# Splitting the expert weights into 16-bit halves in the first graph pass

## What was changed

GpSimd makes both halves of all 64 pieces. It loads a piece of 128x512 into the upper half of the buffer `xc` (three pieces in turn), writes the high half, scales the piece in place, subtracts, and stores both halves in DRAM scratch, all with its own DMA queue. One piece follows each of the 26 mask loads of pass 1; the other 38 stand between the spreading of the second and of the third inverse. The third normalisation, which writes the upper half of `xc`, waits for all stores. The finished halves are loaded once for each expert where the 32-bit weights were loaded; ScalarE, VectorE and GpSimd no longer split anything later, and TensorE waits for the loads.

```diff
+        def w_source(n):
+
+            e, g = n // WG % E, n % WG
+            if n < E * WG:
+                k, f = g * GRAN // FF, g * GRAN % FF
+                return w1[e, k * P:(k + 1) * P, f:f + GRAN].rearrange("p (t f) -> p t f", f=F), w1_dram[e, :, g, :]
+            return w2[e, 2 * g * P:2 * (g + 1) * P, :].rearrange("(t p) f -> p t f", p=P), w2_dram[e, :, g, :]
+
+        def w_halves(n):
+
+            raw_w = xc[:, 0, HALF + n % WRING * GRAN:HALF + (n % WRING + 1) * GRAN].rearrange("p (t f) -> p t f", f=F)
+            both_w = xc[:, 1, HALF + n % WRING * GRAN:HALF + (n % WRING + 1) * GRAN].bitcast(F16)
+            if n < E * WG:
+                parts = both_w.rearrange("p (a t f) -> p a t f", a=2, f=F)
+                return raw_w, both_w, parts[:, 0, :, :], parts[:, 1, :, :]
+            parts = both_w.rearrange("p (t a f) -> p t a f", a=2, f=F)
+            return raw_w, both_w, parts[:, :, 0, :], parts[:, :, 1, :]
...
-                dst = w1p[:, e * WG + 1:(e + 1) * WG + 1, :].rearrange("p g c -> p (g c)").bitcast(F32)
-                sp.dma_start(dst.rearrange("p (k f) -> p k f", k=KT), w1[e].rearrange("(k p) f -> p k f", p=P)).then_inc(w1_staged[e], 16)
+                sp.dma_start(w1p[:, e * WG:(e + 1) * WG, :], w1_dram[e]).then_inc(w1_loaded, 16)
...
+            for i in range(WRING):
+                sp.wait_ge(w_kept[i], 16 * len(range(i, PIECES, WRING)))
             load_w1(0)
...
-                dst = w2p[:, e * WG:(e + 1) * WG, :].rearrange("p g c -> p (g c)").bitcast(F32)
-                sp.dma_start(dst.rearrange("p (t f) -> p t f", t=FT), w2[e].rearrange("(t p) f -> p t f", p=P)).then_inc(w2_staged[e], 16)
+                sp.dma_start(w2p[:, e * WG + 1:(e + 1) * WG + 1, :], w2_dram[e]).then_inc(w2_loaded, 16)
...
             spread_inverse(pool, 0)
+            def load_raw(n):
+
+                if n >= WRING:
+                    pool.wait_ge(w_split, n - WRING + 1)
+                pool.dma_start(w_halves(n)[0], w_source(n)[0]).then_inc(w_raw[n % WRING], 16)
+
+            def split_weights(n):
+
+                raw_w, both_w, high, low = w_halves(n)
+                if n + 2 < PIECES:
+                    load_raw(n + 2)
+                pool.wait_ge(w_raw[n % WRING], 16 * (n // WRING + 1))
+                if n >= WRING:
+                    pool.wait_ge(w_kept[n % WRING], 16 * (n // WRING))
+                nc.gpsimd.tensor_scalar(high, raw_w, W_SCALE, None, ALU.mult).then_inc(w_high, 1)
+                nc.gpsimd.tensor_scalar(raw_w, raw_w, W_SCALE, None, ALU.mult).then_inc(w_high, 1)
+                pool.wait_ge(w_high, 2 * n + 2)
+                nc.gpsimd.tensor_tensor(low, raw_w, high, ALU.subtract).then_inc(w_split, 1)
+                pool.wait_ge(w_split, n + 1)
+                pool.dma_start(w_source(n)[1], both_w).then_inc(w_kept[n % WRING], 16)
+
+            pool.wait_ge(xw_stored, 64)
+            load_raw(0)
+            load_raw(1)
             for t in range(T):
                 pool.wait_ge(masked, T + t + 1)
                 pool.wait_ge(mask_loaded[t % 2], 16 * (KEPT + t // 2))
                 load_mask(t, 1, mask_loaded[t % 2])
+                split_weights(t)
             spread_inverse(pool, 1)
+            for n in range(T, PIECES):
+                split_weights(n)
             spread_inverse(pool, 2)
             for r in range(KEPT):
...
-            for k in range(W2_EARLY, E * WG):
-                src, high, low = w_piece(w2p, k)
-                pool.wait_ge(w2_high, k + 1)
-                nc.gpsimd.tensor_tensor(low, src, high, ALU.subtract).then_inc(w2_low, 1)
...
             second_attention()
-            for k in range(WG):
-                w1_high_half(k)
-            pieces = WG
             for n, (which, m, b) in enumerate(decoder):
                 elu_parts(UNITS + n, m, b, None if which == 1 else DMB)
...
-                if which == 2:
-                    w1_high_half(pieces)
-                    pieces += 1
...
-            for k in range(E * WG - WG - UNITS):
-                w1_high_half(WG + UNITS + k)
-                if k < W2_EARLY:
-                    w2_high_half(k, W_SCALE)
             act.wait_ge(gate_in, 1)
             nc.scalar.activation(gate[:, 1, :], gate[:, 0, :], ACT.Exp).then_inc(gate_exp, 1)
-            scale_w2(W2_EARLY)
-            for k in range(W2_EARLY, E * WG):
-                if k + 1 < E * WG:
-                    scale_w2(k + 1)
-                act.wait_ge(w2_scaled, k + 1 - W2_EARLY)
-                w2_high_half(k, 1.0)
...
+                if half:
+                    for i in range(WRING):
+                        dve.wait_ge(w_kept[i], 16 * len(range(i, PIECES, WRING)))
                 for h in range(2):
...
                 collect(PASSES - 1)
-                for k in range(WG):
-                    w1_low_half(k)
...
-            for k in range(E * WG - WG - UNITS):
-                w1_low_half(WG + UNITS + k)
-                if k < W2_EARLY:
-                    src, high, low = w_piece(w2p, k)
-                    dve.wait_ge(w2_high, k + 1)
-                    nc.vector.scalar_tensor_tensor(low, src, W_SCALE, high, ALU.mult, ALU.subtract).then_inc(w2_low, 1)
...
-            pe.wait_ge(w1_low, E * WG)
-            pe.wait_ge(w2_low, E * WG)
+            pe.wait_ge(w1_loaded, 16 * E)
+            pe.wait_ge(w2_loaded, 16 * E)
```

More of the change, by code:

```diff
@@ L48 @@
 FIRST = 2
-W2_EARLY = 12
+PIECES = 2 * E * WG
+WRING = 3
 PACKED = XRING + 2
@@ L80, in build @@
     e_dram = nc.dram_tensor("e_scratch", [PASSES * KEPT, P, NP], F32, kind="Internal").ap()
+    w1_dram = nc.dram_tensor("w1_scratch", [E, P, WG, 2 * GRAN], F16, kind="Internal").ap()
+    w2_dram = nc.dram_tensor("w2_scratch", [E, P, WG, 2 * GRAN], F16, kind="Internal").ap()
     inv_dram = nc.dram_tensor("inv_scratch", [PASSES, 2, HALF], F32, kind="Internal").ap()
@@ L237, in build @@
         out_written = sem("out_written")
[L238 to L244, removed]
+        w_raw = [sem(f"w_raw{i}") for i in range(WRING)]
+        w_high = sem("w_high")
+        w_split = sem("w_split")
+        w_kept = [sem(f"w_kept{i}") for i in range(WRING)]
+        w1_loaded = sem("w1_loaded")
+        w2_loaded = sem("w2_loaded")
         b1_scaled = sem("b1_scaled")
@@ L664, in bn_sqrt @@
                 nc.scalar.activation(bnsc[:, :, 0], bnsc[:, :, 0], ACT.Sqrt).then_inc(std_ready, 1)
[L666 to L684, removed]
             def elu_parts(n, m, b, bias):
@@ L911, in batch_norm @@
                                                 bnsc[:, k, 2:3], bnsc[:, k, 3:4], ALU.mult, ALU.add).then_inc(bn_applied, 1)
[L913 to L917, removed]
             def elu_sum(n, m, b):
@@ L949, in _ @@
             dve.wait_ge(xc_ready, 2 * PASSES + NB * PASSES)
-            pieces, unit = WG, None
+            unit = None
             for n, (which, m, b) in enumerate(decoder):
                 summed = elu_sum(UNITS + n, m, b)
-                if which == 2:
-                    w1_low_half(pieces)
-                    pieces += 1
                 if unit:
```

## The computation

```python
def reference(x, adj, ...):                    # x 3327x256, adj 3327x3327 (about 1% ones)
    x = x + _L0_gnn_ref(_layernorm(x), adj, adj, ...)
    x = x + _L0_ffn_ref(_layernorm(x)[None], ...)[0]
    return x

def _L0_gnn_ref(X, local_pattern, long_range_pattern, W, V, ...):   # 4 heads of 64
    Xw = jnp.einsum('hnd,hde->hne', Xh, W)
    f1 = jnp.einsum('hnd,hd->hn', Xw, V[:, 0, :, 0])
    f2 = jnp.einsum('hnd,hd->hn', Xw, V[:, 1, :, 0])
    sig = jax.nn.sigmoid(f1[:, :, None] + f2[:, None, :])
    att = masked_softmax(sig)                  # both patterns are adj
    Xa = jnp.einsum('hij,hjd->hid', att, Xw)
    Xn = _batchnorm(Xc, enc_bn_gamma, enc_bn_beta)
    emb = _mlp_block(Xn, enc_mlp_W, ...)       # batchnorm(elu(x @ Wm.T + bm) + x)
    Y = jnp.einsum('hij,hjd->hid', att, Yh)
    Y = jnp.einsum('hnd,hed->hne', Y, W)
    Yc = jax.nn.elu(Yc)
    return _mlp_block(Yc, dec_mlp_W, ...)

def _L0_ffn_ref(x, Wg, bg, W1, b1, W2, b2):    # 8 experts, W1 256x1024, W2 1024x256
    probs = jax.nn.softmax(xt @ Wg + bg, axis=-1)
    top_p, top_i = jax.lax.top_k(probs, 2)     # then normalised to sum 1
    h = jax.nn.relu(jnp.einsum('td,edf->etf', xt, W1) + b1[:, None, :])
    y = jnp.einsum('etf,efd->etd', h, W2) + b2[:, None, :]
    out = jnp.einsum('te,etd->td', combine, y)
```

## The kernel as it stood

| | before |
|---|---|
| median of 3 runs | 1714.66 us |
| lowest and highest | 1706.52 and 1715.05 us |
| profiled execution | 1704.76 us, span 1703.0 us |
| TensorE busy (matmul) | 1433.2 us, 84% |
| ScalarE busy | 1180.8 us, 69% |
| VectorE busy | 1033.8 us, 61% |
| GpSimd busy | 271.7 us, 16% |
| HBM read and written | 210.11 and 110.35 MB |
| mean granted TensorE clock | 0.933 |

### One profiled run, no edit

The page is one execution under the profiler, slowest core; times in us unless marked ns, Lnnn a source line. Parts: engine busy times, 40 slices in busy tenths (PEclk is TensorE's granted clock), DMA queues, the critical chain, the costliest instruction groups (busy, mean ns, idle before and its releaser), DMA issues.

```text
span 1703.0 us, 23264 instructions
## 1 busy us (share of the span) xinstructions
PE 1433.2 (84%) x8001; PEld 831.7 (49%) x8002; DVE 1033.8 (61%) x1120; ACT 1180.8 (69%) x912; POOL 271.7 (16%) x240
## 2 busy tenths in 40 slices
PE   2659999998999899853998989976627999999996
PEld 1335545554555455432333333333526776777774
DVE  4456666767676775583565656669986454454543
ACT  2399999999999999545999999955551222222221
POOL 2100001110000000000000000000042455545543
PEclk9779999999999999976999999998757999999998
DMA  9964437996644386527889898870730222222221
GB/s 153 162 166 173 173 135 240 220 205 146 225 161 171 132 206 166 142 99 252 312 303 343 305 337 302 313 266 31 266 99 23 39 37 42 41 40 39 42 42 23
DMA packets 140353, 279.86 MB, mean 164 GB/s; under 512 B 75161, under 2 KB 119961, under 8 KB 126973
## 3 DMA queue, kind: packets, MB, share of 16 engines
q1 hardware_dynamic: 118738, 247.06, 40.9%
q0 software_dynamic: 21552, 31.96, 15.4%
HBM read 210.11 MB, written 110.35 MB: 188 GB/s over the span
## 4 chain that ended last, share of the span: by engine, by line
PE 39%; ACT 34%; DVE 11%; DMA 10%; issue 4%; SPq 2%; POOL 0%; DVEq 0%; ACTq 0%; POOLq 0%
ACT ring L615 17%; ACT ring L609 16%; PE ps L1169 14%; PE ps L1306 10%; PE ps L1318 9%; DMA mask<-in_adj_t 4%; DMA stage<-xw_scratch 2%; PE ps L1194 2%; DMA xw_scratch<-xc 1%; DVE ring L811 1%; DVE bnst L894 1%; DVE ring L923 1%; PE ps L1258 1%; DMA w1p<-in_w 1%; SPq L444 1%
## 5 line engine op out<-in xcount | busy, mean ns | idle before, releaser
L811 DVE TENSOR_TENSOR ring<-ring,mask 128x3328 f32<-128x3328 f32 x156 | 564.7, 3624 | 368.6 <-ACT ring L615 368.6
L1169 PE MATMUL ps<-ring,stage 128*128 128x416 f32 x1664 | 594.7, 520 | 50.7 <-DMA stage<-xw_scratch 32.4
L609 ACT ACTIVATE ring<-f1b,f2h 128x1664 f32<-128x1664 f32 x312 | 505.9, 1667 | 38.7 <-PE ps L1194 20.3
L1169 PEld LDWEIGHTS ps<-ring,stage 128*128 128x128 f32 x1664 | 319.9, 193 | 325.0 <-issue 297.8
L615 ACT ACTIVATE ring<-ring 128x3328 f32<-128x3328 f32 x156 | 461.8, 2960 | 0.1
L1194 PE MATMUL ps<-ring,stage 128*64 128x416 f32 x1664 | 304.1, 519 | 39.5 <-DMA stage<-xw_scratch 30.9
L1318 PE MATMUL ps<-w2p,hp 128*128 x944 | 303.1, 326 | 0.8 <-DVE hp L1093 0.8
L1306 PE MATMUL ps<-xtp,w1p 128*128 128x128 f16 x2832 | 290.9, 221 | 10.1 <-issue 3.4
L1306 PEld LDWEIGHTS ps<-xtp,w1p 128*128 x2832 | 229.5, 98 | 77.9 <-issue 21.1
L1194 PEld LDWEIGHTS ps<-ring,stage 128*64 128x64 f32 x1664 | 120.5, 138 | 222.6 <-issue 183.7
L752 ACT ACTIVATE ysb<-ps,gate_of 128x256 f32<-128x256 f32 x59 | 27.9, 473 | 246.9 <-PE ps L1318 232.9
(11 more groups left out here) (154 smaller groups left out, 877.0 us busy)
## 6 DMA issues: line engine op xcount, KB each, us to landing
e_scratch<-ring SPq DMA_DIRECT2D x52, 1664.0 KB, 6.0
ring<-e_scratch SPq DMA_DIRECT2D x52, 1664.0 KB, 7.5
mask<-in_adj_t POOLq DMA_DIRECT2D x65, 208.0 KB, 7.3
f1b<-f_scratch SPq DMA_DIRECT2D x8, 1664.0 KB, 10.8
stage<-xw_scratch SPq DMA_DIRECT2D x208, 64.0 KB, 2.9
w1p<-in_w SPq DMA_DIRECT2D x8, 1024.0 KB, 14.4
w2p<-in_w SPq DMA_DIRECT2D x8, 1024.0 KB, 9.8
raw<-inv_scratch SPq DMA_DIRECT2D x8, 416.0 KB, 15.0
```

The lines of the kernel that those rows point to most:

```text
L609: nc.scalar.activation(slot[:, h * HALF:(h + 1) * HALF], f1b[:, gp % 2, h, :], ACT.Tanh, bias=f2h[:, t * H + (gp % 2) * 2 + h:t * H + (gp ...
L811: nc.vector.tensor_tensor(slot.rearrange("p (h n) -> p h n", h=2), slot.rearrange("p (h n) -> p h n", h=2), mask[:, t:t + 1, :].to_broadca ...
L1169: mm = nc.tensor.matmul(ps[:, h * NB + b, 0:BLK], stage[:, s, h * D:h * D + P], first_slot(g)[:, h * HALF + b * BLK:h * HALF + (b + 1) * BLK],
```

## Timing with the edit

Run time went up by 10.7%.

| | before | changed |
|---|---|---|
| median | 1711.07 us (4 runs) | 1894.08 us (4 runs) |
| lowest and highest | 1706.52 and 1715.05 us | 1891.3 and 1894.26 us |
| ratio to before | | 1.1075, 95% interval 1.1051 to 1.1098 |
| span of the profiled execution | 1703.0 us | 1892.1 us |
| GpSimd busy | 271.7 us | 716.5 us |

The account below looks back on a forecast made before the run. GpSimd's pieces, squeezed into gaps of VectorE's mask product, were to delay the denominators: 1715 - 32 + 55 (15 + 52 less about 12 won back) = 1738 us, taken slightly lower as 1732 us, range 1675 to 1790 us.

Parts of the forecast that it names:

- The gain late in the kernel: Decoder and routing, with the weights no longer split there: 14 + 10 + 8 = 32 us saved.
- a wait for the first weight load: Before the decoder: VectorE waits 14.36 us for the first weight load, all of which goes, counted as 14 us.
- the rest of the decoder: Eight decoder blocks, each with two low halves of 0.60 us on its chain: about 10 us saved.
- The routing without GpSimd's subtractions: Some ten small VectorE operations on the chain, 1.30 us beside GpSimd's subtractions in place of 0.35: 8 us saved.
- The exclusion between GpSimd's reads and the mask product: Passes 1 and 2: if the two exclude each other, GpSimd computes only in the 2.39 us gap of each 6.01 us step.
- GpSimd computes only in the gap: Passes 1 and 2: GpSimd works on pieces only in the 2.39 us per step that the 3.62 us mask product leaves free.
- the scaling at 0.6 us: Each of a piece's two GpSimd scalings at 512 columns, estimated at 0.6 us from a 128x128 cast of 0.29 us.
- one piece fills one gap: Passes 1 and 2: one subtraction of 1.17 us and two scalings fill one gap, so 6 us a piece.
- a delay of about 15 us: Pass 1: its 26 pieces sit between mask loads and delay the second denominators by about 15 us.
- 52 us: Third denominators: about 14 pieces left, running alone at about 3.7 us, make VectorE stand still for 52 us.
- GpSimd moves the denominators only after its pieces: Third denominators, wanted by VectorE at 589.8 us: GpSimd moves them only after its last piece.
- The strongest rival, 1686 us: Mask product does not delay GpSimd: 3.7 us a piece, 38 pieces end near 590 us, 1686 us; faster side 0.36.

## Afterwards

### Why the prediction was right in direction and wrong in size

Forecast were 1732 us with a range of 1675 to 1790 us, slower being the likelier side (0.55); 1894.08 us were measured, 104 us above the range.

The main cause: all 64 pieces (loading, splitting and storing 128x512 weights) have to pass GpSimd before the third normalisation, and a piece takes it 5.9 us alone and 12.0 us, two full steps of the graph passes, beside VectorE's mask product. At the moments when VectorE needed the second and the third denominators, 13 and 25 whole pieces were still ahead of their moves in GpSimd's program, and VectorE stood still for 85.1 and 149.9 us. With the arithmetic of the pieces left out and all their DMA kept, the kernel took 1680.45 us; with memsets that take as long as a piece alone but read nothing, 1773.78 us; the real change took 1894.08 us (one run for the memsets, four for each of the others). That is -30 us for the late part (decoder and routing without the old splitting), +93 us for GpSimd's own time and +120 us for the exclusion, that is for GpSimd's reading operations waiting while the mask product runs, against 1710.8 us before.

- **The gain late in the kernel, forecast at 32 us: right in its sum, with luck, since its terms were off and cancelled.** Measured were 30.3 us. The prediction took 14 us for a wait for the first weight load. That row is the time a load was on its way, the second one, issued at 1124.02 us and landed at 1138.4 us; VectorE worked through most of it and was idle for 2.47 us just before the low half that needed it. The first unit of the decoder came 8.6 us earlier, and the rest of the decoder, forecast at 10 us, gained 7.9 us. The routing without GpSimd's subtractions fell by 13.7 us and not by 8 us. The gate's logits took 2.0 us more.
- **The exclusion between GpSimd's reads and the mask product: right, except that GpSimd computes only in the gap.** It was read off small VectorE operations that lasted until a GpSimd subtraction ended (1.30 us in place of 0.35). The reverse holds for the large product: GpSimd's subtraction takes 1.15 us alone and up to 4.14 us beside it, while memsets, which read nothing, took 0.95 to 1.00 us throughout. But a scaling that starts in the gap keeps its 1.48 us when the next product begins 0.6 us later. The Trainium skill, "SBUF — State Buffer", section "Who interferes with whom", says that a VectorE instruction with two SBUF inputs contends with a GpSimd instruction that reads SBUF and not with one that only writes; these runs agree on both halves for operations that start while the product, whose two inputs are in SBUF, runs.
- **The step that failed: the scaling at 0.6 us.** The prediction took it from a 128x128 cast of 0.29 us; four times the width at that rate would already be 1.16 us, and it measured 1.50 us (16-bit result) and 1.47 us (32-bit, in place). Then the three operations are 4.1 us and not the 2.4 us that by the prediction's count just fill the gap of 2.39 us. The first scaling is released at the end of a product, the second starts 1.3 us later in the gap, and the subtraction falls into the next product and waits it out. So "one piece fills one gap" became one piece in two steps: 12.0 us in place of 6. Alone the piece became 5.9 us in place of 3.7. Both rates that the sum used were short by a factor of 1.6 to 2. The Trainium skill, "GPSIMD Engine Reference", section "4.1 Engine selection", has GpSimd about twice slower than VectorE with two inputs and roughly at line rate with one. Here the two-input subtraction of 128x512 took 1.15 us, against 0.69 us for VectorE's two-input low half of that size before. The one-input scaling took 1.50 us, longer than the subtraction, against 0.38 us for VectorE's one-input operation on 128x416; there the measurement decides.
- **What followed from it.** Only 13 of the 26 pieces of pass 1 were done or ending when VectorE wanted the second denominators, so the first stop was 85 us, where a delay of about 15 us was forecast. The second was 150 us and not 52 us: 25 pieces at 5.87 us, against 14 at 3.7 us.
- **GpSimd moves the denominators only after its pieces: right, but moving them elsewhere saves little.** With those moves given to SyncE's queue at their old times the kernel took 1878.21 us, 16 us less; VectorE then stood 195.3 us at the third normalisation, which writes over the pieces' buffers and so waits for their last store.
- **The strongest rival, 1686 us, for a mask product that does not hold GpSimd up: its condition was not enough.** It rested on the same 3.7 us a piece. Without the exclusion, but with a piece of 5.9 us, 1773.78 us was measured. The added DMA traffic, which the prediction did not price, cost nothing that could be seen: in the kernel that kept it all and left out the arithmetic, the DMA engines' share in pass 1 rose from 0.89 to 1.05, and the third denominators were inverted at 590.4 us, against 589.7 us before.

### What to carry to other kernels

Before idle time of one engine is filled with work, take each new operation's duration from a row of that very operation and size, and see which of the operations can start in a gap that the neighbour leaves, not only whether they fit into the sum of the gaps: here the one that missed its gap cost the piece a whole step. Work on a shared in-order queue also needs its deadline counted in the same unit, here the pieces left when the next consumer asks, since moving the consumer's transfer to another queue only moves the wait to the next thing that depends on the work. In these runs GpSimd's memsets, which only write, ran beside the two-operand VectorE product for free; the operations that read did not.

### What was not expected of the hardware

- GpSimd's scaling of 128x512 took 1.50 us with a 16-bit and 1.47 us with a 32-bit result, longer than its two-operand subtraction of the same shape (1.15 us). A memset of 128x1024 took 0.95 us, one of 128x256 0.31 us.
- The waiting is almost all on GpSimd's side. Its operations were up to 3.3 us longer (4.79 against 1.50 us), every second one of VectorE's products in one stretch of pass 1 by 0.45 us (4.07 against 3.62 us); in pass 2 most of the products beside them kept their 3.62 us. With memsets in place of the reading operations, and the same DMA issues between them, none of the 156 products took over 3.63 us.
- An operation of GpSimd that reads and starts in the gap is not held up by the product that begins over it: the 32-bit scaling that started at 351.47 us took 1.48 us, though a product began at 352.08 us.
- In the stops the granted TensorE clock fell to its lower level: 0.50, which is 1.2 GHz, from 700 to 800 us, a stretch without a single matmul. In the 132 us after the second stop it was 0.93 on average.
